# Gate products of a feed-forward block: five of eight blocks in two halves of 224 rows instead of 336 + 112, and an earlier table load

## Chip, cores, metric

The kernel runs on all 8 cores of one Trainium2 chip, each core on its own four batch elements, with no exchange between cores. The metric is the device time of the slowest core, in microseconds (us).

## The reference, cut to what matters

```
x   : 32 x 112 x 256        ctx : 32 x 375 x 256      (per core: 4 elements)
x   = x + cross_attention(layernorm(x), ctx)           # 16 heads of 64, keys/values from layernorm(ctx)
f   = layernorm(x)                                     # 448 rows per core, 256 wide
g   = silu((f @ w1.T) * s1) * ((f @ w2.T) * s2)        # 256 -> 1024, "gate blocks"
h   = gelu((g @ h1.T) * t1)                            # 1024 -> 1024, stage M
h   = gelu((h @ h2.T) * t2)                            # 1024 -> 1024, stage N
out = x + (h @ w3.T) * s3                              # 1024 -> 256, stage F
```

w1, w2, h1, h2 and w3 are ternary. An activation is kept as two rounded parts (`_hi` and `_lo`), and each product is made with both, so one product of a 128-row slice of weights is two matmuls.

## The kernel before, in words

Every engine runs a stream written out by hand, and the engines wait on each other through semaphores. The attention of the four elements runs in eight groups. What the change touches is the seam between the last group and the feed-forward part, in `last_attention_and_first_products` (TensorE), with the matching code on ScalarE (`silu`, `gated_head`) and VectorE (`gated`, `gated_tail`, `look_late`).

A gate block m (0 to 7) has two units, `("G", m)` with w1 and `("H", m)` with w2: a unit is 128 outputs for all 448 rows of the core. It is made by two slices of weights (KC = 2) times two parts, so by 4 matmuls (line 843), each with its own load of 128x128 weights.

TensorE's order at the seam is: the attention's last outputs (`add_outputs`, line 627); then, while VectorE adds them to x (line 1302) and norms the last element's 112 rows (lines 1307 to 1314, `x_n`), the first 5 units for the other three elements' 336 rows; the transposes of the last element's rows (line 784); 2 more units for 336 rows; a wait for the last rows' `f_lo` (line 1320); the missing 112 rows of those 7 units; the other 9 units for 448 rows; and then stage M. Stage M makes its units 0 and 1 together, and their matmuls for slice k wait for gate block k (`hidden_ready`).

ScalarE rounds the last rows to `f_hi` (line 1040, `empty_rows`), loads the Silu table with a one-element activation (line 1116), and per block runs silu (line 1123) and the rounding to `a_hi` (line 1128). VectorE per block multiplies (`gated`, line 1463) and subtracts (`gated_tail`, `a_lo`, line 1468). `gate` and `full` have two buffers each. VectorE also looks through 10 pieces of the late weights for low bits (`look_late`, line 1326): one after gate block 5, one after block 7's product and before its subtraction, the rest later; stage N's code path hangs on the result, through unit `("Z", 1)`.

PSUM has 8 banks of 512 columns. Each unit has one bank, taken in turn, and `open_ff` waits until the bank's reader before is done.

Of the kernel before, what the change touches and what calls it, by code (L numbers as in the profile page):

```python
# [7 lines left out]
ALU = mybir.AluOpType  # L8
# [13 lines left out]
P = 128  # L22
# [22 lines left out]
FF_COLS = sum(W_COLS.values())  # L45
EARLY = W_FIRST["h2"]
LOOK = 1024
LOOKS_AFTER = (5, 7)
EARLY_LOOKS = EARLY // LOOK
LATE_LOOKS = (FF_COLS - EARLY) // LOOK  # L50
WARM_UPS, WARM_UPS_BETWEEN = 16, 3
# [25 lines left out]
LOOKS_BEHIND = {4: 2, 5: 2, 6: 2}  # L77
VECTOR_LOOK_AT = 6
FIRST_KEYS = GROUP + 2
COPY, COPY_LANES = 512, 3  # L80
LOAD, LOAD_LANES = 1024, 2

# [72 lines left out]
def readers(unit):  # L155

    return {"X": "AD", "L": "A", "Q": "A", "K": "A", "V": "A", "S": "R", "P": "O", "QK": "E", "W": "Y", "T": "AD", "Z": "D",
            "G": "A", "H": "D", "M": "A", "N": "A", "F": "D"}[unit[0]]


def frees(unit):

    return "A" if unit[0] == "X" else readers(unit)[-1]
# [12 lines left out]
def slot_bank(g, n):  # L176

    return RINGS + 2 * (g % SLOTS) + n


def banks_of(user):

    if user in PROLOGUE:
        return [PROLOGUE.index(user) % 8]
    if user in RING:
        return [RING.index(user) % RINGS]
    if user[0] == "QK":
        return [slot_bank(user[1], n) for n in range(2)]
    if user[0] == "S":
        return [slot_bank(PAIRS_OF[user[1] + 1][2], 0)]  # L190
    if user[0] == "X":
        return [slot_bank(PAIRS_OF[2 * user[1] - 1][2], user[2])]
    if user == ("Z", 0):
        return [slot_bank(FINAL[0] - 1, 0)]
    if user == ("W", E - 1):
        return [slot_bank(FINAL[1] + 1, 1)]
    if user == ("T", E - 1):
        return [slot_bank(FINAL[1], 1)]
    if user == ("T", E - 2):
        return [slot_bank(FINAL[1] + 1, 0)]  # L200
    if user[0] == "W":
        return [slot_bank(PAIRS_OF[2 * user[1] + 3][0], 0)]
    if user[0] == "T":
        return [slot_bank(PAIRS_OF[user[1] + 6][0], 1)]
    return [FF_BANKS[FF_UNITS.index(user) % 8]]


FF_BANKS = (banks_of(("T", E - 2)) + banks_of(("S", GROUPS - 1)) + banks_of(("P", GROUPS - 1))
            + [slot_bank(FINAL[0], 0), slot_bank(FINAL[1], 0), slot_bank(FINAL[0], 1)] + banks_of(("W", E - 1)) + banks_of(("T", E - 1)))
assert sorted(FF_BANKS) == list(range(8))  # L210


def user_before(user, bank):

    earlier = [u for u in USERS[:USERS.index(user)] if bank in banks_of(u)]
    return earlier[-1] if earlier else None
# [78 lines left out]
def program(nc, io, out):  # L295
    ff_copy = nc.dram_tensor("ff_copy", [P, FF_COLS], F32, kind="Internal").ap()
    with ExitStack() as ctx:
# [170 lines left out]
        def wait_ready(eng, unit):  # L468
            eng.wait_ge(unit_ready, PLACE[unit] + 1)

        def wait_emptied(eng, unit, engine):
            eng.wait_ge(emptied[engine], count(engine, unit))

        def bank(unit):
            return banks[:, banks_of(unit)[0], :]

        def last_den_bank(n):
            return banks[:, slot_bank(FINAL[n], 0), 0:NQ]
# [6 lines left out]
        with nc.Block() as block:  # L485
# [121 lines left out]
            def _(pe):  # L607
# [184 lines left out]
                    nc.tensor.matmul(ps[0:1, 0:1], low_seen[:, i:i + 1], ones[:, 0:1], start=True, stop=True).then_inc(unit_ready, 1)  # L792

                def open_ff(unit):
                    n = FF_UNITS.index(unit)
                    if n < 3 or n in (6, 7):
                        before = [("T", E - 2), ("S", GROUPS - 1), ("P", GROUPS - 1), None, None, None, ("W", E - 1), ("T", E - 1)][n]
                        wait_emptied(pe, before, frees(before))
                    elif n < 5:
                        pe.wait_ge(last_rden, n - 2)  # L800
                    elif n == 5:
                        pe.wait_ge(last_normed, 1)
                    else:
                        before = FF_UNITS[n - 8]
                        wait_emptied(pe, before, readers(before))
                    return bank(unit)

                def group(t):
                    if t:
# [30 lines left out]

                def passes(ps, w, part, k, m, cols, first, last, w_of, x_of):
                    for i in range(2):
                        made = nc.tensor.matmul(ps[:, cols], w_of(w[:, k, m * P:(m + 1) * P]), x_of(part[i][:, k, cols]),  # L843
                                                start=first and i == 0, stop=last and i == 1)
                    return made

                def last_attention_and_first_products(exact):
                    w_of, x_of = views(exact)
                    e = E - 1
                    opened = {}  # L850

                    def gate_unit(unit, cols):
                        if unit not in opened:
                            opened[unit] = open_ff(unit)
                        for k in range(KC):
                            made = passes(opened[unit], w1 if unit[0] == "G" else w2, fT, k, unit[1], cols, k == 0,
                                          k == KC - 1, w_of, x_of)
                        return made

                    gates = FF_UNITS[:2 * HC]  # L860
                    before, now = slice(0, EARLY_ROWS), slice(EARLY_ROWS, ROWS)
                    sum_rows(GROUPS - 1)
                    for n in range(2):
                        last_dens(n)
                    pv(GROUPS - 1)
                    for n in range(2):
                        last_values(n)
                    transpose_rows(e - 1)
                    open_banks(("W", e))
                    pe.wait_ge(o_split, GROUPS - 1)  # L870
                    add_outputs(e, range(GROUP))
                    pe.wait_ge(o_split, GROUPS)
                    add_outputs(e, range(GROUP, PAIRS - LAST_PAIRS))
                    for n in range(2):
                        pe.wait_ge(last_split, n + 1)
                        add_outputs(e, [PAIRS - LAST_PAIRS + n])
                    for u in gates[0:5]:
                        gate_unit(u, before)
                    transpose_rows(e)
                    for u in gates[5:7]:  # L880
                        gate_unit(u, before)
                    wait_emptied(pe, ("T", e), "D")
                    for n, u in enumerate(gates):
                        gate_unit(u, now if n < 7 else slice(0, ROWS)).then_inc(unit_ready, 1)

                    hidden("M", h1, act_a, GATED, w_of, x_of)

                def hidden(name, w, part, ready, w_of, x_of):

                    for ms in [(0, 1)] + [(m,) for m in range(2, HC)]:  # L890
                        if name == "M" and ms == (HC - 2,):
                            sum_low_bits(1)
                        ps = [open_ff((name, m)) for m in ms]
                        for k in range(HC):
                            if ms[0] == 0:
                                pe.wait_ge(hidden_ready, ready + k + 1)
                            for i, m in enumerate(ms):
                                made = passes(ps[i], w, part, k, m, slice(0, ROWS), k == 0, k == HC - 1, w_of, x_of)
                                if k == HC - 1:
                                    made.then_inc(unit_ready, 1)  # L900

# [70 lines left out]
            def _(act):  # L972
# [138 lines left out]
                for n in range(2):  # L1111
                    last_head_of_o(n)
                empty_rows(E - 2)
                empty_rows(E - 1)

                nc.scalar.activation(q_w[0:1, 0:1], q_w[0:1, 0:1], ACT.Silu)

                def silu(m):
                    wait_ready(act, ("G", m))

                    if m >= 2:
                        wait_emptied(act, ("H", m - 2), "D")
                    nc.scalar.activation(gate[:, m % 2, :], bank(("G", m))[:, 0:ROWS], ACT.Silu,
                                         scale=s1[:, m:m + 1]).then_inc(act_emptied, 1)

                def gated_head(m):
                    wait_emptied(act, ("H", m), "D")
# [20 lines left out]
            def _(dve):  # L1148
# [308 lines left out]
                def gated(m):  # L1457
                    wait_ready(dve, ("H", m))
                    wait_emptied(dve, ("G", m), "A")

                    if m >= 2:
                        dve.wait_ge(hidden_ready, GATED + m - 1)
                    nc.vector.scalar_tensor_tensor(out=full[:, m % 2, :], in0=bank(("H", m))[:, 0:ROWS], scalar=s2[:, m:m + 1],
                                                   in1=gate[:, m % 2, :], op0=ALU.mult, op1=ALU.mult).then_inc(dve_emptied, 1)

                def gated_tail(m):
                    dve.wait_ge(gated_heads, m + 1)
# [5 lines left out]
                for m in range(1, HC):  # L1473
                    gated(m)
                    gated_tail(m - 1)
                    if m in LOOKS_AFTER:
                        look_late(LOOKS_AFTER.index(m))
                gated_tail(HC - 1)
                for n in range(2, 6):
                    look_late(n)  # L1480
                for name, dst, stage in (("M", act_b, 0), ("N", act_a, 1)):
# [65 lines left out]
```

## Time and profile before

| | |
|---|---|
| device time, median of 3 runs | 230.52 us |
| lowest of them | 230.06 us |
| span of the profiled execution, slowest core | 227.9 us |
| spans of the 8 cores | 225.8 to 227.9 us |
| TensorE busy | 219.6 us (96% of the span) |
| VectorE busy | 170.3 us (75%) |
| ScalarE busy | 109.0 us (48%) |

The span runs from the first to the last instruction of one profiled execution on its slowest core; the profile has no further time for that execution, and the median of the runs lies 2.6 us above the span. A busy TensorE is not TensorE at its peak, since matmuls overlap: what counts is how far apart their starts are.

### The profile page before, as it was taken

To read this page: it belongs to the slowest core of one execution; us is meant where nothing else is said; L and a number is where in the kernel's file an instruction comes from. 1 tells how busy PE (TensorE), PEld (TensorE's weight loads), DVE (VectorE), ACT (ScalarE), POOL (GpSimd) and SP (SyncE) were. 2 spreads that over 40 slices of the span, in tenths; PEclk is the share of its full clock that TensorE was granted. 3 is DMA by queue.
4 is the path that set the end of the run, shared out by engine and by line. 5 is a ranking of instruction groups with operands and counts; after the bars stand their busy time and mean duration, and the time that the engine had idled before them with its cause. 6 is when DMAs were issued, how large, how long until landed. Compare 5 with 4: busy or idle time off the path is not lost.

```text
span 227.9 us, 5298 instructions; the slowest of 8 cores (225.8 to 227.9 us)
## 1 busy us (share of the span) xinstructions
PE 219.6 (96%) x2172; PEld 201.2 (88%) x2172; DVE 170.3 (75%) x358; ACT 109.0 (48%) x195; POOL 15.2 (7%) x50
## 2 busy tenths in 40 slices
PE   7799999999999999999999999999999999999990
PEld 7688899898898898998998988999999899999990
DVE  2999999999948999949899599758999731333242
ACT  2578687644525626487485694138642121212200
POOL 3000600000820031000000000000000000000000
PEclk9999999999999999999999999999999999999998
DMA  5999867777757677757887400999000000000002
GB/s 114 268 348 322 231 124 156 158 147 158 130 119 270 202 239 210 220 133 160 166 151 163 124 4 13 265 303 322 24 0 0 3 0 0 0 0 3 0 20 67
DMA packets 13097, 30.40 MB, mean 133 GB/s; under 512 B 1424, under 2 KB 2960, under 8 KB 12816
## 3 DMA queue, kind: packets, MB, share of 16 engines
q1 hardware_dynamic: 12672, 29.68, 50.8%
q8 instruction: 19, 0.31, 0.6%
q10 hardware_dynamic: 400, 0.36, 0.5%
q14 instruction: 6, 0.05, 0.1%
HBM read 29.58 MB, written 11.99 MB: 182 GB/s over the span
## 4 chain that ended last, share of the span: by engine, by line
PE 88%; DVE 7%; DMA 1%; issue 1%; ACT 0%; DVEq 0%; ACTq 0%
PE banks L627 35%; PE banks L843 28%; PE banks L711 9%; PE banks L742 8%; PE banks L909 3%; DMA ctx_in<-in_ctx_dram 1%; PE banks L635 1%; PE banks L729 1%; DVE wkv_lo L1365 1%; DVE x_n L1216 1%; DVE x_stats L1204 1%; PE banks L761 1%; PE banks L752 1%; PE banks L784 0%; DVE stats L1155 0%
## 5 line engine op out<-in xcount | busy, mean ns | idle before, releaser
L1140 ACT ACTIVATE full<-banks,smalls 128x448 f32<-128x448 f32 x16 | 10.0, 635 | 39.3 <-PE banks L843 39.3
L1035 ACT ACTIVATE probs<-banks 128x672 f32<-128x672 f32 x32 | 20.9, 734 | 11.6 <-PE banks L711 11.6
L1255 DVE RECIPROCAL oT<-banks 128x448 f32<-128x448 f32 (+1 forms) x8 | 22.2, 2774 | 1.7 <-PE banks L729 1.7
L843 PE MATMUL banks<-b_lo,h 128*128 128x448 f32 x64 | 23.4, 365 | 0.0
L843 PE MATMUL banks<-b_hi,h 128*128 128x448 f32 x64 | 23.4, 365 | 0.0
L843 PE MATMUL banks<-a_hi,ff_early 128*128 128x448 f32 x64 | 23.3, 364 | 0.0
L843 PE MATMUL banks<-a_lo,ff_early 128*128 128x448 f32 x64 | 23.2, 362 | 0.0
L990 ACT COPY keys<-banks 128x375 f32<-128x375 f32 x32 | 15.1, 474 | 16.9 <-PE banks L627 16.8
L711 PE MATMUL banks<-q_full,keys 64*64 64x112 f32 x768 | 21.3, 260 | 0.0
L994 ACT COPY v<-banks 128x512 f32<-128x512 f32 x24 | 14.1, 588 | 13.7 <-PE banks L627 13.7
L711 PEld LDWEIGHTS banks<-q_full,keys 64*64 64x64 f32 x768 | 18.9, 133 | 2.0 <-issue 0.6
L627 PE MATMUL banks<-ctxT_hi,wkv_hi 128*128 128x376 f32 x60 | 20.4, 340 | 0.1
L627 PE MATMUL banks<-ctxT_lo,wkv_hi 128*128 128x376 f32 x60 | 20.1, 335 | 0.0
L627 PE MATMUL banks<-ctxT_hi,wkv_lo 128*128 128x376 f32 x60 | 20.1, 335 | 0.0
L627 PE MATMUL banks<-wkv_hi,ctxT_hi 128*128 128x512 f32 x48 | 19.5, 407 | 0.0
L742 PEld LDWEIGHTS banks<-probs,v 128*64 128x64 f32 x360 | 17.4, 136 | 1.9 <-issue 1.7
L742 PE MATMUL banks<-probs,v 128*64 128x112 f32 x360 | 19.1, 261 | 0.0
L627 PE MATMUL banks<-wkv_hi,ctxT_lo 128*128 128x512 f32 x48 | 18.8, 391 | 0.0
L627 PE MATMUL banks<-wkv_lo,ctxT_hi 128*128 128x512 f32 x48 | 18.7, 390 | 0.0
L1486 DVE CAST a_hi<-full 128x448 fp32r<-128x448 f32 x8 | 3.1, 393 | 17.6 <-ACT full L1140 17.6
L1223 DVE TENSOR_SCALAR probs<-probs 128x672 f32<-128x672 f32 x32 | 14.8, 505 | 0.9 <-ACT probs L1035 0.2
L843 PE MATMUL banks<-f_hi,ff_early 128*128 128x448 f32 (+2 forms) x46 | 14.0, 323 | 0.0
(177 smaller groups left out, 488.9 us busy)
## 6 DMA issues: line engine op xcount, KB each, us to landing
ff_copy<-in_ff_dram SPq DMA_DIRECT2D x44, 256.0 KB, 5.1
ff_early<-ff_copy SPq DMA_DIRECT2D x12, 512.0 KB, 5.0
h<-ff_copy SPq DMA_DIRECT2D x8, 512.0 KB, 9.7
ctx_in<-in_ctx_dram SPq DMA_DIRECT2D x3, 384.0 KB, 13.0
raw_q<-in_wq_dram SPq DMA_DIRECT2D x4, 256.0 KB, 9.0
raw_o<-in_wo_dram SPq DMA_DIRECT2D x1, 1024.0 KB, 13.0
w<-ff_copy SPq DMA_DIRECT2D x1, 1024.0 KB, 15.8
raw_kv_K<-in_wkv_K_dram SPq DMA_DIRECT2D x3, 256.0 KB, 8.7
```

The source lines that it names most:

```text
L627: last = nc.tensor.matmul(out, a, b, start=start and n == 0, stop=stop and n == len(passes) - 1)
L711: last = nc.tensor.matmul(banks[first:first + HALF, slot_bank(g, h), c * NQ:(c + 1) * NQ], keys[rows, m, c * SP_ + first:c * SP_ + first + ...
L742: last = nc.tensor.matmul(ps[h * D:(h + 1) * D, n * NQ:(n + 1) * NQ], v[0:KEYS_IN[c], c, 2 * (g % PAIRS) + h, :], probs[0:KEYS_IN[c], g % ...
L843: made = nc.tensor.matmul(ps[:, cols], w_of(w[:, k, m * P:(m + 1) * P]), x_of(part[i][:, k, cols]), start=first and i == 0, stop=last and ...
L909: made = nc.tensor.matmul(ps[r][0:NQ, 0:DIM], x_of(act_a[i][:, k, r * NQ:(r + 1) * NQ]), w_of(w3_tile[:, k, :]), start=k + i == 0, stop=k ...
L990: nc.scalar.copy(keys[:, m, 0:SK], bank(("K", e, m))[:, 0:SK]).then_inc(act_emptied, 1)
L994: nc.scalar.copy(v[:, c, 8 * half:8 * half + 8, :], bank(("V", e, half, c))[0:SP_, :].rearrange("p (h d) -> p h d", d=D)).then_inc(act_emp ...
L1035: nc.scalar.activation(probs[:, g % PROBS].rearrange("p h c n -> p h (c n)"), banks[0:SP_, first:first + 2, 0:SC * NQ], ACT.Exp).then_inc( ...
L1140: nc.scalar.activation(full[:, m % 2, :], bank((name, m))[:, 0:ROWS], ACT.Gelu, scale=s[:, m:m + 1]).then_inc(act_emptied, 1)
L1223: nc.vector.tensor_scalar(p, p, float(np.exp(-CLIP)), float(np.exp(CLIP)), ALU.max, ALU.min).then_inc(clipped, 1)
L1255: nc.vector.reciprocal(rden[:, cols], bank(("S", t))[:, cols]).then_inc(rden_ready, 1)
L1486: nc.vector.tensor_copy(dst[0][:, m, :], full[:, m % 2, :]).then_inc(hidden_heads, 1)
```

## The change

Gate blocks 0 to 4 (`SPLIT = 5`, 10 units) are made in two halves of 224 rows (`HALF_ROWS`), elements 0 and 1 first and elements 2 and 3 later. Seven of the ten early halves stand before the last rows' transposes (`UNITS_BEFORE_LAST_ROWS`) and three behind; then come all ten late halves, and then the 6 units of blocks 5 to 7 for 448 rows. The early halves of G and H of a block share one bank (columns 0 to 223 and 224 to 447), and the late halves share another. For four blocks the two banks are neighbours, and silu and the multiplication read both with one instruction; for block 4 they use two instructions of 224. Silu of a split block waits for H, not G. Late halves of blocks 3 and 4 and the whole units wait for banks of earlier blocks. ScalarE's one-element Silu, and so the table's load, comes ahead of the rounding of the last rows. The look after block 7's product moves behind block 7's subtraction.

```diff
-LOOKS_AFTER = (5, 7)
+LOOKS_AFTER = (5, HC)
+SPLIT = 5
+HALF_ROWS = ROWS // 2
+UNITS_BEFORE_LAST_ROWS = 7
...
+GATE_BANKS = [[DEN_1, T_LAST], [T_ROWS, W_OUT], [S_SUMS, P_VALUES], [VALUES_0, DEN_1], [DEN_0, T_LAST]]
+WHOLE_BANKS = [T_ROWS, W_OUT, S_SUMS, P_VALUES, DEN_0, T_LAST, VALUES_0, DEN_1]
+WHOLE_UNITS = FF_UNITS[2 * SPLIT:]
+FF_BANKS_OF = {(g, m): GATE_BANKS[m] for m in range(SPLIT) for g in "GH"}
+FF_BANKS_OF.update({u: [WHOLE_BANKS[n % 8]] for n, u in enumerate(WHOLE_UNITS)})
...
+        def gate_banks(unit):
+            if unit[1] >= SPLIT:
+                return [bank(unit)[:, 0:ROWS]]
+            first, then = banks_of(unit)
+            cols = slice(0, HALF_ROWS) if unit[0] == "G" else slice(HALF_ROWS, ROWS)
+            if then == first + 1:
+                return [banks[:, first:then + 1, cols]]
+            return [banks[:, first, cols], banks[:, then, cols]]
...
+                def open_gates_early(m):
+                    if m == 0:
+                        pe.wait_ge(last_rden, 2)
+                    if m == 1:
+                        wait_emptied(pe, ("T", E - 2), frees(("T", E - 2)))
+                    if m == 2:
+                        wait_emptied(pe, ("S", GROUPS - 1), frees(("S", GROUPS - 1)))
+                    if m == 3:
+                        pe.wait_ge(last_normed, 1)
+                    if m == 4:
+                        pe.wait_ge(last_rden, 1)
+                def open_gates_late(m):
+                    if m == 0:
+                        wait_emptied(pe, ("T", E - 1), frees(("T", E - 1)))
+                    if m == 1:
+                        wait_emptied(pe, ("W", E - 1), frees(("W", E - 1)))
+                    if m == 2:
+                        wait_emptied(pe, ("P", GROUPS - 1), frees(("P", GROUPS - 1)))
+                    if m >= 3:
+                        wait_emptied(pe, ("H", 0), frees(("H", 0)))
...
-                    for u in gates[0:5]:
-                        gate_unit(u, before)
-                    transpose_rows(e)
-                    for u in gates[5:7]:
-                        gate_unit(u, before)
+                    wait_emptied(pe, ("T", e - 1), "D")
+                    for n, u in enumerate(halves):
+                        if n == UNITS_BEFORE_LAST_ROWS:
+                            transpose_rows(e)
+                        if u[0] == "G":
+                            open_gates_early(u[1])
+                        gate_half(u, 0)
                     wait_emptied(pe, ("T", e), "D")
-                    for n, u in enumerate(gates):
-                        gate_unit(u, now if n < 7 else slice(0, ROWS)).then_inc(unit_ready, 1)
+                    for u in halves:
+                        if u[0] == "G":
+                            open_gates_late(u[1])
+                        gate_half(u, 1).then_inc(unit_ready, 1)
+                    for u in FF_UNITS[2 * SPLIT:2 * HC]:
+                        gate_unit(u, open_ff(u)[:, 0:ROWS], slice(0, ROWS)).then_inc(unit_ready, 1)
...
                 empty_rows(E - 2)
+
+                nc.scalar.activation(q_w[0:1, 0:1], q_w[0:1, 0:1], ACT.Silu)
                 empty_rows(E - 1)
 
-                nc.scalar.activation(q_w[0:1, 0:1], q_w[0:1, 0:1], ACT.Silu)
-
                 def silu(m):
-                    wait_ready(act, ("G", m))
+                    wait_ready(act, ("H" if m < SPLIT else "G", m))
...
                 gated_tail(HC - 1)
+                look_late(LOOKS_AFTER.index(HC))
```

## Rows read from the trace of the kernel before

**Rows 1.** The page: span, TensorE's busy time, chain by engine.

```profile
span 227.9 us, 5298 instructions; the slowest of 8 cores (225.8 to 227.9 us)
...
PE 219.6 (96%) x2172; PEld 201.2 (88%) x2172; DVE 170.3 (75%) x358; ACT 109.0 (48%) x195; POOL 15.2 (7%) x50
...
PE 88%; DVE 7%; DMA 1%; issue 1%; ACT 0%; DVEq 0%; ACTq 0%
```

**Rows 2.** The chain that ended last: start, length, what, how many.

```profile
67.94 0.66 PE banks L635 x6
...
150.69 0.42 DVE x_n L1314
...
151.25 0.38 PE banks L784 x2
151.63 30.78 PE banks L843 x168
182.41 0.12 PE banks L792 x2
...
215.09 7.54 PE banks L909 x64
```

**Rows 3.** TensorE's timeline at the seam: start, length, instruction.

```profile
147.87 0.31 PE L843 MATMUL banks<-f_hi,ff_early 128*128 128x336 f32 x1
...
151.40 0.40 PE L843 MATMUL banks<-f_hi,ff_early 128*128 128x336 f32 x1
151.64 0.32 PE L843 MATMUL banks<-f_lo,ff_early 128*128 128x336 f32 x1
...
152.56 0.32 PE L843 MATMUL banks<-f_lo,ff_early 128*128 128x336 f32 x1
...
152.76 0.27 PE L843 MATMUL banks<-f_lo,ff_early 128*128 128x112 f32 x1
...
155.67 0.28 PE L843 MATMUL banks<-f_lo,ff_early 128*128 128x112 f32 x1
155.78 0.42 PE L843 MATMUL banks<-f_hi,ff_early 128*128 128x448 f32 x1
156.04 0.37 PE L843 MATMUL banks<-f_lo,ff_early 128*128 128x448 f32 x1
...
163.05 0.36 PE L843 MATMUL banks<-a_hi,ff_early 128*128 128x448 f32 x1
```

**Rows 4.** ScalarE's timeline at the seam.

```profile
151.67 0.35 ACT L1040 CAST f_hi<-banks 128x224 fp32r<-128x224 f32 x1 [5.42 <-PE banks L784]
152.03 1.28 ACT L1116 ACT_TABLE_LOAD   x1
...
153.44 1.39 ACT L1123 ACTIVATE gate<-banks,smalls 128x448 f32<-128x448 f32 x2
```

**Rows 5.** VectorE's timeline, from the last rows to stage M.

```profile
152.05 0.39 DVE L1320 TENSOR_TENSOR f_lo<-banks,f_hi 128x224 fp32r<-128x224 f32 x1 [0.94 <-ACT f_hi L1040]
154.19 1.44 DVE L1463 SCALAR_TENSOR_TENSOR full<-banks,smalls,gate 128x448 f32<-128x448 f32 x2 [1.75 <-PE banks L843]
...
156.29 0.69 DVE L1463 SCALAR_TENSOR_TENSOR full<-banks,smalls,gate 128x448 f32<-128x448 f32 x1
...
158.99 0.68 DVE L1463 SCALAR_TENSOR_TENSOR full<-banks,smalls,gate 128x448 f32<-128x448 f32 x1
...
166.20 0.61 DVE L1468 TENSOR_TENSOR a_lo<-full,a_hi 128x448 fp32r<-128x448 f32 x1
166.73 4.59 DVE L1326 TENSOR_REDUCE low_parts<-h 128x1 f32<-128x1024 uint16 x4
```

**Rows 6.** VectorE in stage M: the low bits' sum, and a cast that had to wait.

```profile
178.63 0.16 DVE L1353 TENSOR_REDUCE low_seen<-low_parts 128x1 f32<-128x10 f32 x1
...
179.91 0.39 DVE L1486 CAST b_hi<-full 128x448 fp32r<-128x448 f32 x1 [0.17 <-ACT full L1140]
```

**Rows 7.** Windows: stretch, busy by engine, granted clock, DMA share, GB/s.

```profile
151.60:156.20 4.60, 4.60 (x39) 4.59 (x38) 2.29 (x4) 4.28 (x8) 0.00 (x0) 1.00 1.01 312
```

More of the change, by code:

```diff
@@ L204, in banks_of @@
         return [slot_bank(PAIRS_OF[user[1] + 6][0], 1)]
[L205 to L210, printed above, removed]
+    return FF_BANKS_OF[user]
+T_ROWS, S_SUMS, P_VALUES, W_OUT, T_LAST = (banks_of(u)[0] for u in (
+    ("T", E - 2), ("S", GROUPS - 1), ("P", GROUPS - 1), ("W", E - 1), ("T", E - 1)))
+DEN_0, DEN_1, VALUES_0 = slot_bank(FINAL[0], 0), slot_bank(FINAL[1], 0), slot_bank(FINAL[0], 1)
+assert sorted((T_ROWS, S_SUMS, P_VALUES, W_OUT, T_LAST, DEN_0, DEN_1, VALUES_0)) == list(range(8))
+GATE_BANKS = [[DEN_1, T_LAST], [T_ROWS, W_OUT], [S_SUMS, P_VALUES], [VALUES_0, DEN_1], [DEN_0, T_LAST]]
+assert len(GATE_BANKS) == SPLIT and all(first + 1 == then for first, then in GATE_BANKS[:-1])
+WHOLE_BANKS = [T_ROWS, W_OUT, S_SUMS, P_VALUES, DEN_0, T_LAST, VALUES_0, DEN_1]
+WHOLE_UNITS = FF_UNITS[2 * SPLIT:]
+FF_BANKS_OF = {(g, m): GATE_BANKS[m] for m in range(SPLIT) for g in "GH"}
+FF_BANKS_OF.update({u: [WHOLE_BANKS[n % 8]] for n, u in enumerate(WHOLE_UNITS)})
 def user_before(user, bank):
@@ L475, in bank, with bank_of_whole, gate_rows @@
             return banks[:, banks_of(unit)[0], :]
+        def bank_of_whole(unit):
+            return banks_of(unit)[0]
+        def gate_banks(unit):
[6 more added lines that the diff above has]
+            return [banks[:, first, cols], banks[:, then, cols]]
+        def gate_rows(part, unit):
+            if unit[1] >= SPLIT:
+                return [part]
+            first, then = banks_of(unit)
+            halves = part.rearrange("p (h n) -> p h n", h=2)
+            return [halves] if then == first + 1 else [halves[:, 0, :], halves[:, 1, :]]
         def last_den_bank(n):
@@ L794, in open_ff @@
                 def open_ff(unit):
[L795 to L801, printed above, removed]
-                        pe.wait_ge(last_normed, 1)
[L803 to L806, printed above, removed]
+                    b = bank_of_whole(unit)
+                    before = user_before(unit, b)
+                    wait_emptied(pe, before, frees(before))
+                    return banks[:, b, :]
+                def open_gates_early(m):
[6 more added lines that the diff above has]
+                    if m == 3:
+                        pe.wait_ge(last_normed, 1)
+                    if m == 4:
[9 more added lines that the diff above has]
+                        wait_emptied(pe, ("H", 0), frees(("H", 0)))
                 def group(t):
@@ L842, in passes @@
                     for i in range(2):
-                        made = nc.tensor.matmul(ps[:, cols], w_of(w[:, k, m * P:(m + 1) * P]), x_of(part[i][:, k, cols]),
+                        made = nc.tensor.matmul(ps, w_of(w[:, k, m * P:(m + 1) * P]), x_of(part[i][:, k, cols]),
                                                 start=first and i == 0, stop=last and i == 1)
@@ L849, in last_attention_and_first_products, with gate_unit, gate_half @@
                     e = E - 1
[L850 to L854, printed above, removed]
+                    def gate_unit(unit, out, cols):
+                        w = w1 if unit[0] == "G" else w2
                         for k in range(KC):
-                            made = passes(opened[unit], w1 if unit[0] == "G" else w2, fT, k, unit[1], cols, k == 0,
-                                          k == KC - 1, w_of, x_of)
-                        return made
-                    gates = FF_UNITS[:2 * HC]
-                    before, now = slice(0, EARLY_ROWS), slice(EARLY_ROWS, ROWS)
+                            made = passes(out, w, fT, k, unit[1], cols, k == 0, k == KC - 1, w_of, x_of)
+                        return made
+                    def gate_half(unit, half):
+                        cols = slice(half * HALF_ROWS, (half + 1) * HALF_ROWS)
+                        place = slice(0, HALF_ROWS) if unit[0] == "G" else slice(HALF_ROWS, ROWS)
+                        return gate_unit(unit, banks[:, GATE_BANKS[unit[1]][half], place], cols)
+                    halves = FF_UNITS[:2 * SPLIT]
                     sum_rows(GROUPS - 1)
@@ L897, in hidden @@
                             for i, m in enumerate(ms):
-                                made = passes(ps[i], w, part, k, m, slice(0, ROWS), k == 0, k == HC - 1, w_of, x_of)
+                                made = passes(ps[i][:, 0:ROWS], w, part, k, m, slice(0, ROWS), k == 0, k == HC - 1, w_of, x_of)
                                 if k == HC - 1:
@@ L1113, in _ @@
                 empty_rows(E - 2)
+                nc.scalar.activation(q_w[0:1, 0:1], q_w[0:1, 0:1], ACT.Silu)
                 empty_rows(E - 1)
-                nc.scalar.activation(q_w[0:1, 0:1], q_w[0:1, 0:1], ACT.Silu)
                 def silu(m):
-                    wait_ready(act, ("G", m))
+                    wait_ready(act, ("H" if m < SPLIT else "G", m))
                     if m >= 2:
                         wait_emptied(act, ("H", m - 2), "D")
-                    nc.scalar.activation(gate[:, m % 2, :], bank(("G", m))[:, 0:ROWS], ACT.Silu,
-                                         scale=s1[:, m:m + 1]).then_inc(act_emptied, 1)
+                    for part, scores in zip(gate_rows(gate[:, m % 2, :], ("G", m)), gate_banks(("G", m))):
+                        last = nc.scalar.activation(part, scores, ACT.Silu, scale=s1[:, m:m + 1])
+                    last.then_inc(act_emptied, 1)
                 def gated_head(m):
@@ L1462, in gated @@
                         dve.wait_ge(hidden_ready, GATED + m - 1)
-                    nc.vector.scalar_tensor_tensor(out=full[:, m % 2, :], in0=bank(("H", m))[:, 0:ROWS], scalar=s2[:, m:m + 1],
-                                                   in1=gate[:, m % 2, :], op0=ALU.mult, op1=ALU.mult).then_inc(dve_emptied, 1)
+                    for part, scores, gates in zip(gate_rows(full[:, m % 2, :], ("H", m)), gate_banks(("H", m)),
+                                                   gate_rows(gate[:, m % 2, :], ("H", m))):
+                        last = nc.vector.scalar_tensor_tensor(out=part, in0=scores, scalar=s2[:, m:m + 1], in1=gates,
+                                                              op0=ALU.mult, op1=ALU.mult)
+                    last.then_inc(dve_emptied, 1)
                 def gated_tail(m):
```

## The prediction

> **What bounds the kernel now.** I read the page first: TensorE is busy 96% of the span and holds 88% of the chain that ended last [rows 1]. The reader should take from this that only what moves TensorE's starts can move the end. Next the chain in order of time, around the seam where the change lies: `x_n` of the last rows ends at 151.11, the transposes start at 151.25, and from there on the chain is TensorE alone, through L843 and L909 [rows 2]. So there are two things to price: how long TensorE takes from 151.25 until stage M starts at 163.05, which is 11.80 us, and whether anything in stage M waits for the gate blocks. Third, TensorE's timeline there, for the distance between starts (the pitch) by width [rows 3]:
>
> - 448 rows: 156.04 to 163.05 over 35 matmuls, 0.200 us
> - 336 rows: 151.64 to 152.56 over 6, 0.153 us
> - 112 rows: 152.76 to 155.67 over 26, 0.112 us
>
> A third of the columns of 336 costs nearly three quarters of the time. Three pieces of 112 would cost 0.336; the short matmul hardly pays. The granted clock was 1.00 in this stretch, the 2.4 GHz level, after unbroken work [rows 7]. Last, ScalarE and VectorE, for when blocks are ready and banks come free [rows 4, 5].
>
> **The price of 224 rows** is not in the trace. From above, the nearest row is the 256-column matmul of L909 with 112 weight columns: 7.54 / 64 = 0.118 [rows 2]. From below, the step from 448 to 336 (0.047 for 112 columns) carried on gives 0.153 - 0.047 = 0.106; but the 112-row matmul did not go below 0.112 with the same 128x128 weights, and the 128-column transposes, 0.66 / 6 = 0.110 [rows 2], stand at the same level although they are wider. So something that doesn't depend on the moving columns holds the pitch at about 0.11, and 224 columns lie just under it. I take 0.112, with bounds 0.106 and 0.118.
>
> The Trainium skill has a rule for each half of this, in TensorE: Matmul & The Clock Gate. Its section Back-to-back issue gap gives N / 2.4 + 2.5 ns, which is 0.096 us for 224, as an estimate; its section LDWEIGHTS (loading the stationary operand) gives weight columns / 1.2, or 0.107 us for 128 columns, whatever is moved. By the first rule the sum below would gain another 0.8 us; by it the 112-row matmul should have taken 0.049, and the row shows 0.112, so in this stage the second rule is the one that the trace agrees with.
>
> **TensorE's sum.** Before: 7 units x 4 x 336 rows, 7 x 4 x 112 and 9 x 4 x 448: 28 + 28 + 36 = 92 matmuls. After: 10 x 4 x 2 = 80 of 224 rows and 6 x 4 = 24 of 448.
>
> Ahead of the transposes stood 5 units: 20 x 0.153 = 3.06, from 147.87 to 150.94, 0.31 before the transposes. Now 7 early halves: 28 x 0.112 = 3.14, until 151.01 (at 0.118: 151.17). `x_n` is still what ends last, the transposes still start at 151.25, and these 28 matmuls are covered. The cover is worth 0.24; beyond it each further 0.01 us of pitch costs 0.28.
>
> From the transposes' start: 0.15 for them (151.25 to 151.40), then the first product, which took 0.24 in place of 0.153 [rows 3] and so 0.20 at the new width, 11 more early ones (1.23), 40 late ones (4.48), the first of 448, 0.26 as at 155.78 [rows 3], and 23 more (4.60): 10.92 against 11.80. **Gain 0.88**; with 0.118 for the 51 that aren't first 0.57, with 0.106 about 1.19.
>
> **The late half's start.** It comes at 152.83. It waits for `f_lo`, which starts at 152.05 and ends at 152.44 [rows 5]: no stall, 0.4 spare, as the transposes and ScalarE's rounding behind them haven't moved.
>
> **New waits on banks.** The late half of G3 reuses block 0's early bank and waits for `gated(0)`. H0 is complete about 153.9 (152.83, 7 pitches, and 0.28 for the last one to end); silu takes 0.70 (two in 1.39 [rows 4]) and the product 0.72 (two in 1.44 [rows 5]): free at 155.4. G3 is due at 152.83 + 24 x 0.112 = 155.52. Spare: 0.1. Queued behind this wait are all matmuls that follow. G7 reuses a bank of block 4. VectorE's pace was 1.35 per block (156.29 to 158.99 for two [rows 5]); `gated(1)` starts about 155.55 after silu(1), `gated(2)` 157.0, `gated(4)` 159.7; it is two instructions of 224, priced at 2 x 0.39 = 0.78 by the 224-wide `f_lo` [rows 5] against 0.68 whole, so free at 160.5. G7 is due at 157.31 + 0.26 + 15 x 0.200 = 160.57. Spare again 0.1. Bounds for the two together: 0 and 0.3 us; I take 0.1, since both are computed to be just in time and a semaphore's way isn't in my sum. The 224-wide instructions on ScalarE (0.35 each [rows 4]) add about 0.1 in block 4 only, beside VectorE, which sets the pace. A satisfied wait costs nothing: in before, the units of 336 rows each began with one too, without a longer step.
>
> **Stage M's supply.** M starts near 162.2. Its matmuls for k = 7 are due 28 x 0.200 later, 167.8. Before, `a_lo` of block 7 ended at 166.81, due 168.65. Now VectorE runs 0.7 later from `gated(2)` on and 0.1 more after block 4, but the look of 1.15 (four in 4.59 [rows 5]) has gone behind it: 166.81 + 0.8 - 1.15 = 166.5. Spare 1.3, so the moved look pays for the later start; without it the spare would be about 0.15. What is queued behind: five looks instead of four, ending about 172.2 instead of 171.3, so the first casts of stage M's outputs come 0.9 later. VectorE had caught up with ScalarE by 179.91, where it waits again, and the low bits' sum at 178.63 [rows 6] would come near 179.6; unit Z, which reads it, is due some 0.9 earlier than its 182.41 of before [rows 2], 181.5. Spare enough. Stage M's banks are read 8 units before they are wanted. Cost 0.
>
> **The table load.** It took 1.28 at 152.03, and silu(0) began right behind it, at 153.44 [rows 4]. Now ScalarE does it in the 5.42 us in which it waited for the transposes. Gain on TensorE's chain 0: silu(0) can't start before 153.9 any more, as it waits for H0's late half. If the load stayed where it was, it would end 0.4 before that. It costs nothing unless it ran beyond 151.67.
>
> **Sum:** -0.88 + 0.1 = -0.8 on the span of 227.9, giving 227.1; with the 2.6 between span and median, **229.7 us**, from 229.3 (0.106, no stall) to 230.3 (0.118, 0.3 of stall). About 2% (4.6 us) is what a measurement of this kernel can tell from no change, so this is forecast as no change.
>
> **Rivals.**
>
> - *The banks set the pace.* If reading two banks with one instruction costs 0.1 more per block on each of ScalarE and VectorE, or the handovers do, `gated(0)` comes 0.1 late and `gated(4)` 0.5 late: TensorE stalls 0.5 before G7 and the gain falls to 0.4, 230.1; at 0.9 it is gone, 230.5. For: both spares are 0.1. Against: ScalarE and VectorE read as many columns as before. Chance 0.15.
> - *A short matmul is dear* (the slower side). Place: all 80 halves. The 112-row matmul costs 1.0 ns per column, the 256-column one 0.46. If the level at 112 is a rate that holds below 256 columns, 224 rows cost 0.224: the 28 covered ones then end at 154.14 and put the transposes off by 2.9, and the other 52 cost 5.8 more; with the gain taken off, 238.4. A price halfway between 112 and 336 rows, 0.133, gives 0.4 + 1.1 - 0.8, so 231.2. It decides from a pitch of 0.125 on, where the gain is spent. Against: the transposes of 128 columns at 0.110, no dearer than 112. Chance 0.08, half of it beyond 2%.
> - *The columns alone set the price*, as in the skill's first rule. Worked out from rows, the slope of 0.42 ns per column taken on without its fixed part, 224 rows would cost 0.094 and the sum gains 0.9 more: 228.8. Against it is the 112-row level. Chance 0.04.
> - *It doesn't do what it says.* TensorE's order is written out, so the halves can't fail to appear; only the table load could come back before the first silu, and by the above that moves nothing. No chance of its own.
>
> **How the numbers follow.** The forecast has 0.73. With the banks' case (0.15) it covers 229.3 to 230.5. To these I add the runs' own scatter, 230.06 to 230.52 before, and the milder half of the dear matmul: range 229.0 to 231.3, which leaves out about 0.08 for the remaining cases and somewhat more for scatter. Faster by over 2%: 0.01. Slower by over 2%: 0.05. Within: 0.94.
>
> **What the profile after would show.** Right: starts of 128x224 matmuls 0.112 apart; transposes at the same distance behind `x_n`; stage M 10.9 to 11.1 after the transposes' start; silu(0) right behind H0's late half; the table load inside ScalarE's long wait; no gap between M's matmuls. Wrong: a gap at G3's late half or before G7, released by VectorE's L1463 counterpart (the banks), transposes started by TensorE and not by `x_n` (a dear pitch), or a gap in M before k = 5 to 7 (supply).

## The result, and the profile after

The changed kernel took 229.19 us (median of 20 runs) against 230.04 us for the kernel before (20 runs) in the same comparison. The ratio is 0.9967, with a 95% interval of 0.9955 to 0.9978: 0.76 us faster, between 0.5 and 1.0. Two of the 20 runs of the kernel before took 257 and 258 us; some runs of the kernels below are that slow, with a lower granted clock on the cores of a die, and the ratios leave them out. Forecast were 0.8 us less, 229.7 for a kernel of 230.5. The gain is a third of a percent, far under the 2% from which a difference counts here, so it is no change, as forecast; that the seam became shorter is read from the traces.

The page and the chain of the changed kernel (start, length, what, how many). L891, L815, L823 and L965 are the L843, L784, L792 and L909 of before.

```profile
span 227.3 us, 5326 instructions; the slowest of 8 cores (225.3 to 227.3 us)
...
149.57 3.12 PE banks L891 x28
152.69 0.10 issue
152.79 0.38 PE banks L815 x2
153.17 29.91 PE banks L891 x172
183.08 0.12 PE banks L823 x2
183.20 32.56 PE banks L891 x160
215.76 7.54 PE banks L965 x64
```

Read it against [rows 2]. The stretch behind the transposes, which holds the gate blocks and the first 96 matmuls of stage M, is 29.91 us long; it was 30.78: 0.87 less. The last stage, 7.54, is as long as before. The 160 matmuls between them (the last 32 of stage M and the 128 of stage N) take 32.56, as before:

```profile
182.53 32.56 PE banks L843 x160
```

The spans themselves (227.9 and 227.3) are no measure of the change. The profiled core of the changed kernel comes to its first gate matmul 1.54 us later than that of the kernel before (149.41 against 147.87), and that start differs from core to core: 147.2 to 148.6 in the kernel before, 147.5 to 149.5 now. The distance from the transposes to stage M does not: it is 11.79 to 11.80 us on all eight cores before, and 10.91 to 10.94 now.

TensorE's timeline at the seam of the changed kernel answers to [rows 3].

```profile
149.41 0.26 PE L891 MATMUL banks<-f_hi,ff_early 128*128 128x224 f32 x1
149.51 0.28 PE L891 MATMUL banks<-f_lo,ff_early 128*128 128x224 f32 x1
...
152.42 0.27 PE L891 MATMUL banks<-f_lo,ff_early 128*128 128x224 f32 x1
152.79 0.38 PE L815 MATMUL banks<-ident,x_n 112*128 112x112 f32 x2
152.94 0.35 PE L891 MATMUL banks<-f_hi,ff_early 128*128 128x224 f32 x1
153.13 0.28 PE L891 MATMUL banks<-f_lo,ff_early 128*128 128x224 f32 x1
...
154.36 0.28 PE L891 MATMUL banks<-f_hi,ff_early 128*128 128x224 f32 x1
...
157.04 0.30 PE L891 MATMUL banks<-f_hi,ff_early 128*128 128x224 f32 x1
157.18 0.27 PE L891 MATMUL banks<-f_lo,ff_early 128*128 128x224 f32 x1
...
158.86 0.37 PE L891 MATMUL banks<-f_hi,ff_early 128*128 128x448 f32 x1
...
162.07 0.41 PE L891 MATMUL banks<-f_hi,ff_early 128*128 128x448 f32 x1
162.32 0.36 PE L891 MATMUL banks<-f_lo,ff_early 128*128 128x448 f32 x1
...
163.72 0.36 PE L891 MATMUL banks<-a_hi,ff_early 128*128 128x448 f32 x1
```

Three readings. The pitch (the distance from start to start) of 224 rows is (152.42 - 149.51) / 26 = 0.112 us. From the first gate matmul to the transposes it is 3.38 us, as in before (147.87 to 151.25): the seven early halves fit under the norm. From the transposes to stage M it is 163.72 - 152.79 = 10.93 us, where it was 11.80.

ScalarE and VectorE of the changed kernel (one fence for each) answer to [rows 4] and [rows 5].

```profile
147.77 1.28 ACT L1171 ACT_TABLE_LOAD   x1
...
153.21 0.34 ACT L1096 CAST f_hi<-banks 128x224 fp32r<-128x224 f32 x1 [3.94 <-PE banks L815]
155.45 0.64 ACT L1180 ACTIVATE gate<-banks,smalls 128x448 f32<-128x448 f32 x1 [1.90 <-PE banks L891]
...
166.94 0.57 ACT L1185 CAST a_hi<-full 128x448 fp32r<-128x448 f32 x1 [0.78 <-DVE full L1522]
```

```profile
153.59 0.39 DVE L1377 TENSOR_TENSOR f_lo<-banks,f_hi 128x224 fp32r<-128x224 f32 x1 [0.94 <-ACT f_hi L1096]
156.23 0.68 DVE L1522 SCALAR_TENSOR_TENSOR full<-banks,smalls,gate 128x448 f32<-128x448 f32 x1 [2.25 <-ACT gate L1180]
...
161.14 0.81 DVE L1522 SCALAR_TENSOR_TENSOR full<-banks,smalls,gate 128x224 f32<-128x224 f32 x2
...
166.82 1.34 DVE L1528 TENSOR_TENSOR a_lo<-full,a_hi 128x448 fp32r<-128x448 f32 x2
168.08 5.72 DVE L1383 TENSOR_REDUCE low_parts<-h 128x1 f32<-128x1024 uint16 x5
```

The table's load now lies in ScalarE's wait for the transposes, and silu(0), at 155.45, waits for TensorE and not for the table. Block 0 is free at 156.23 + 0.68 = 156.91, and G3's late half starts at 157.04; block 4 is free at 161.95, and G7 starts at 162.07. Both start on time by the pitch. The matmul behind each of them comes 0.14 and 0.25 later instead of 0.112 and 0.200: so much, 0.08 us in all, is what the new bank waits seem to cost. One instruction over two banks takes 0.68 us, no more than over one; two of 224 take 0.81.

### The profile page after: what moved, and what is told of

Read it like the earlier page. It is cut to its first block, busy times and chain, and to the rows that moved or that the text cites. A ratio compares the mean times of both kernels' runs of the same rounds, so it can differ in the third digit from the quotient of the medians.

```text
span 227.3 us, 5326 instructions; the slowest of 8 cores (225.3 to 227.3 us)
## 1 busy us (share of the span) xinstructions
PE 219.4 (96%) x2184; PEld 200.7 (88%) x2184; DVE 170.8 (75%) x359; ACT 109.1 (48%) x196; POOL 15.2 (7%) x50
## 4 chain that ended last, share of the span: by engine, by line
PE 90%; DVE 6%; DMA 2%; issue 1%; ACT 0%; DVEq 0%; ACTq 0%
PE banks L658 36%; PE banks L891 29%; PE banks L742 9%; PE banks L773 8%; PE banks L965 3%; DMA ctx_in<-in_ctx_dram 2%; PE banks L666 1%; PE banks L760 1%; DVE wkv_lo L1422 1%; DVE x_n L1273 1%; DVE x_stats L1261 1%; PE banks L783 1%; PE banks L792 1%; PE banks L815 0%; DVE stats L1212 0%
## 5 line engine op out<-in xcount | busy, mean ns | idle before, releaser
L891 PE MATMUL banks<-b_lo,h 128*128 128x448 f32 x64 | 23.4, 365 | 0.0
L891 PE MATMUL banks<-b_hi,h 128*128 128x448 f32 x64 | 23.4, 365 | 0.0
L891 PE MATMUL banks<-a_hi,ff_early 128*128 128x448 f32 x64 | 23.3, 364 | 0.0
L891 PE MATMUL banks<-a_lo,ff_early 128*128 128x448 f32 x64 | 23.2, 362 | 0.0
L891 PE MATMUL banks<-f_hi,ff_early 128*128 128x224 f32 (+1 forms) x52 | 13.5, 297 | 0.0
```

Source lines behind the costliest of these rows:

```text
L891: made = nc.tensor.matmul(ps, w_of(w[:, k, m * P:(m + 1) * P]), x_of(part[i][:, k, cols]), start=first and i == 0, stop=last and i == 1)
```

## The experiments

Theory: the gain is TensorE's own work at the seam (104 matmuls instead of 92, but cheaper ones), and neither the table's load nor the moved look adds to it; VectorE stands 0.1 us away from stopping TensorE. Rivals: the load or the look carries the gain; the bank waits have room; the price of a short matmul goes by its columns. All ratios are to the kernel before on the same chip, with a 95% interval behind them. I give the seam (transposes to stage M) and the whole (first gate matmul to stage M), which in the changed kernel are 10.93 and 163.72 - 149.41 = 14.31 us, and before 11.80 and 15.18.

**The parts, one at a time.**

```diff
 (table_only: kernel before)
                 empty_rows(E - 2)
+                nc.scalar.activation(q_w[0:1, 0:1], q_w[0:1, 0:1], ACT.Silu)
                 empty_rows(E - 1)
-                nc.scalar.activation(q_w[0:1, 0:1], q_w[0:1, 0:1], ACT.Silu)
 (halves_only: changed kernel; the load back as above, and)
-LOOKS_AFTER = (5, HC)
+LOOKS_AFTER = (5, 7)
-                look_late(LOOKS_AFTER.index(HC))
```

> The kernel before with the Silu table's load alone moved ahead of the last rows' rounding. My theory: nothing on TensorE's chain changes, ratio 1.000 (within 0.001), the seam from the transposes' start to stage M stays 11.80 us, silu(0) starts about 0.1 us earlier. Rival, that the load was part of the gain: ratio 0.998 or lower and a shorter seam.

Measured: 1.0007 (0.9994 to 1.0019); seam 151.76 to 163.56, 11.80 us.

> The changed kernel with the table's load put back behind the rounding and the moved look put back ahead of block 7's subtraction, so that only the halves are left. My theory: the whole gain stays, ratio 0.9965 (0.9955 to 0.998), seam 10.93 us, table loaded some 0.3 us before H0 is complete; the spare time of block 7's rounded pair falls from 1.1 us to nearly nothing, a stall of at most 0.1 us before k = 7. Rival, that the moved look or load carries the gain: ratio 1.000 or a gap of 0.5 us or more in stage M.

Measured: 0.9961 (0.9948 to 0.9974); seam 152.18 to 163.11, 10.93 us. The rows that show how near the old places come to hurting, ScalarE's and then VectorE's:

```profile
152.97 1.28 ACT L1172 ACT_TABLE_LOAD   x1
```

```profile
166.75 1.21 DVE L1383 TENSOR_REDUCE low_parts<-h 128x1 f32<-128x1024 uint16 x1
167.88 0.61 DVE L1528 TENSOR_TENSOR a_lo<-full,a_hi 128x448 fp32r<-128x448 f32 x1
```

Block 7's pair is ready at 168.49 and due 28 x 0.200 behind 163.11, at 168.71: 0.2 us to spare and no stop. So the halves are all of the gain that these runs can show, and the other two edits buy only room.

**Where the early halves stand.**

```diff
-UNITS_BEFORE_LAST_ROWS = 7
+UNITS_BEFORE_LAST_ROWS = 8        (units8; 6 in units6)
```

> The changed kernel with 6 early halves ahead of the transposes. My theory: the transposes start at the same distance behind the norm, with 0.7 us of idle TensorE ahead of them, and the unit that moved behind them costs its 0.45 us: seam 11.37 us, ratio to before about 0.9985. Rival, if the last rows' rounding and not TensorE set the seam: no change against the changed kernel.

Measured: 0.9983 (0.9969 to 0.9998); seam 151.72 to 163.10, 11.38 us, whole 14.75.

> The changed kernel with 8 early halves ahead of the transposes instead of 7. My theory: the wait for the last rows' norm vanishes (8 x 4 x 0.112 = 3.58 us of cover against 3.38), transposes about 0.2 us later, but 2 early units behind them end before the rounded rows are there, 1.2 to 1.3 us after the transposes' start, a stall of about 0.2; end of the seam 0.0 to 0.15 us earlier than in the changed kernel, ratio to before 0.996. Rival, if TensorE's wait for the norm were the cost: 0.24 us gained in full.

Measured: 0.9967 (0.9955 to 0.9979); whole 149.13 to 163.44, 14.31 us, as in the changed kernel. TensorE's rows:

```profile
152.59 0.28 PE L891 MATMUL banks<-f_lo,ff_early 128*128 128x224 f32 x1
152.70 0.36 PE L815 MATMUL banks<-ident,x_n 112*128 112x112 f32 x2
...
153.69 0.27 PE L891 MATMUL banks<-f_lo,ff_early 128*128 128x224 f32 x1
154.01 0.34 PE L891 MATMUL banks<-f_hi,ff_early 128*128 128x224 f32 x1
154.19 0.28 PE L891 MATMUL banks<-f_lo,ff_early 128*128 128x224 f32 x1
```

The wait for the norm is gone: the transposes follow at once. What was won there is lost at 153.69, where TensorE waits 0.2 us for the rounded rows, and in the 0.07 by which the first matmul behind a wait is slower. The wait was not removed but moved.

**Four blocks instead of five.**

```diff
-SPLIT = 5
+SPLIT = 4
...
-WHOLE_BANKS = [T_ROWS, W_OUT, S_SUMS, P_VALUES, DEN_0, T_LAST, VALUES_0, DEN_1]
+WHOLE_BANKS = [DEN_0, T_LAST, T_ROWS, W_OUT, S_SUMS, P_VALUES, VALUES_0, DEN_1]
...
+                    pe.wait_ge(last_rden, 1)     (ahead of the whole units)
```

> The changed kernel with four split blocks instead of five (whole units' banks put in another order). TensorE's own work falls by 16 x 0.112 less, 8 x 0.200 more, so 0.19 us. My theory: with 7 early halves ahead of the transposes only one stands behind them, it ends 0.65 us after their start, and TensorE waits for the last rows' rounding until about 1.25 after it: seam 11.3 us, some 0.4 longer than with five. Rival, that fewer halves are simply cheaper: seam 10.7 us.

Measured: 0.9979 (0.9969 to 0.9990); seam 151.73 to 163.15, 11.42 us, 0.49 longer.

```profile
152.29 0.27 PE L891 MATMUL banks<-f_lo,ff_early 128*128 128x224 f32 x1
153.06 0.34 PE L891 MATMUL banks<-f_hi,ff_early 128*128 128x224 f32 x1 [0.50 <-DVE f_lo L1378]
```

The late half starts 1.33 us behind the transposes, with the rounded rows as its releaser. Fewer halves are cheaper for TensorE and dearer for the kernel: eight early halves do not fill the time until the last rows are there, and ten do. Six split blocks were not run.

**How near VectorE is.** In two_reads each split block is read with two instructions. In late_product and late_product2 one more look of 1.15 us stands ahead of block 0's product, in the first into a new tile, in the second into a column that exists.

```diff
 (two_reads)
-            if then == first + 1:
-                return [banks[:, first:then + 1, cols]]
...
 (late_product2; late_product writes to spare, a new tile sb("spare", [P, 1]) ahead of early)
+                wait_ready(dve, ("H", 0))
+                wait_emptied(dve, ("G", 0), "A")
+                nc.vector.tensor_reduce(low_seen[:, 1:2], early[:, 0:LOOK]..., ALU.max)
                 gated(0)
```

> The changed kernel, but silu and the product read every split block with two instructions of 224 rows instead of one over two banks; TensorE's instructions are the same. By my sum VectorE's spare ahead of G3's late half and G7 is 0.1 us. Theory: gated(0) ends 0.27 us later, TensorE waits about 0.15 at G3's late half and 0.3 to 0.5 more before G7, seam 11.3 to 11.5 us. Rival, that the bank waits have room to spare: seam 10.93 us, no change.

Measured: 0.9987 (0.9969 to 1.0004); seam 153.09 to 164.53, 11.44 us. TensorE's rows at G3's late half and at G7:

```profile
157.23 0.27 PE L889 MATMUL banks<-f_lo,ff_early 128*128 128x224 f32 x1
157.54 0.37 PE L889 MATMUL banks<-f_hi,ff_early 128*128 128x224 f32 x1
157.75 0.28 PE L889 MATMUL banks<-f_lo,ff_early 128*128 128x224 f32 x1
...
162.44 0.37 PE L889 MATMUL banks<-f_lo,ff_early 128*128 128x448 f32 x1
162.82 0.47 PE L889 MATMUL banks<-f_hi,ff_early 128*128 128x448 f32 x1
163.13 0.37 PE L889 MATMUL banks<-f_lo,ff_early 128*128 128x448 f32 x1
```

TensorE stops in both places, for 0.2 us each, and each time its next start is 0.1 late. This is the rival of the banks, made to happen: 0.51 us of the 0.87 is gone.

> The changed kernel with one extra look of 1.15 us on VectorE between block 0's silu and its product; TensorE and ScalarE unchanged. Theory: TensorE stops at G3's late half for about 1.0 us (1.15 less the spare of 0.1), and only there; seam 11.95 us, so that the whole gain is gone, ratio to before about 1.001. Rival, that the spare is larger: a smaller stop by as much.

Measured: 1.0107 (1.0074 to 1.0140, from three runs), so 0.010 more than expected. The stop was there, but first gate matmul to stage M took 15.50 us, stage M up to unit Z 20.00 instead of 19.36, and the 160 matmuls behind Z 33.24 instead of 32.56: each 448-row matmul there started 0.004 to 0.007 us further behind the one ahead of it. Whether that came from the stop or from the new tile, the next run tells, which has the look without the tile:

> The changed kernel with the same extra look of 1.15 us ahead of block 0's product as in late_product, but written into a column that exists already, so that no tensor moves in SBUF. Theory: the stop at G3's late half is the same, 1.0 to 1.1 us, and the distance of 448-row matmuls is 0.200 us again; first early half to stage M 15.4 us, ratio to before 1.001. Rival, that the stop itself sets off the slower matmuls (0.208 us): ratio 1.010 again.

Measured: 1.0006 (0.9985 to 1.0027); whole 148.49 to 163.86, 15.37 us, stage M up to Z 19.37 and behind it 32.56 again. TensorE's row with its releaser:

```profile
156.00 0.27 PE L891 MATMUL banks<-f_lo,ff_early 128*128 128x224 f32 x1
157.17 0.37 PE L891 MATMUL banks<-f_hi,ff_early 128*128 128x224 f32 x1 [0.89 <-DVE full L1522]
```

Of 1.15 us put on VectorE, 1.06 arrive in the whole (15.37 - 14.31): the spare at G3 was 0.1. Between late_product and late_product2 the rows show 1.44 us of difference (0.13 in the whole, 0.63 and 0.68 behind it), and the ratios 2.3; the rest lies just within what three runs leave open.

**The price by width.** Cut at 256 rows instead of 224 (`CUT = 256`; G's early half in columns 0 to 255, H's from 256, always two reading instructions). It was run once, for its trace.

> The changed kernel with the five split blocks cut at 256 rows instead of 224 (256 early, 192 late, always two reading instructions). Measures the pitch by width at 128 weight columns. Theory, a floor of 0.112 us that columns do not lower: 192 rows 0.112 and 256 rows 0.118 to 0.120. Rival, price by columns: 192 rows under 0.105. Rival, a dearer rate below 256 columns: 192 rows above 224's 0.112. The seam is not the question here, as ScalarE and VectorE have more instructions: 11.4 us or more.

TensorE's rows, early and late:

```profile
148.07 0.28 PE L889 MATMUL banks<-f_lo,ff_early 128*128 128x256 f32 x1
...
151.02 0.28 PE L889 MATMUL banks<-f_lo,ff_early 128*128 128x256 f32 x1
...
151.69 0.28 PE L889 MATMUL banks<-f_lo,ff_early 128*128 128x256 f32 x1
...
152.87 0.28 PE L889 MATMUL banks<-f_lo,ff_early 128*128 128x256 f32 x1
...
155.08 0.28 PE L889 MATMUL banks<-f_lo,ff_early 128*128 128x192 f32 x1
...
155.53 0.27 PE L889 MATMUL banks<-f_lo,ff_early 128*128 128x192 f32 x1
```

192 rows: 0.45 / 4 = 0.112, the floor. 256 rows have two prices in this one trace: 2.95 / 26 = 0.1135 ahead of the transposes, below the 0.118 to 0.120 that I expected, and 1.18 / 10 = 0.118 behind them, as expected. The first is the same on all eight cores; the second is 0.117 to 0.118 on six and 0.113 to 0.114 on cores 1 and 7, and what makes the difference stays open. So 112, 192 and 224 rows cost the same, and 256 up to 5% more, against a linear price and against a dearer rate below 256. (By the 0.42 ns per column between 336 and 448 rows, 192 would cost 0.081.) The seam was 11.51 us, for the two reading instructions, as in two_reads.

**The slower 448-row matmuls.** Three runs of the changed kernel with only an unused tile added: 32 bytes ahead of the early weights (shifted), 64 bytes there (shifted64), 32 bytes ahead of everything (all_shifted).

```diff
+        spare = sb("spare", [P, 1])     ([P, 16] in shifted64; ahead of wkv_hi in all_shifted)
```

> The changed kernel with nothing changed but one unused tile of 32 bytes per partition ahead of the early weights, so that these and what lies over them start 32 bytes later. Theory, that the address is what made the 448-row matmuls slower in late_product: 0.208 us from start to start in stages M and N, ratio to before 1.005 (0.9967 plus 1.9 us). Rival, that it was the extra look or the stop: 0.200 us, ratio 0.9967.

> The changed kernel with an unused tile of 64 bytes per partition ahead of the early weights, in place of the 32 bytes of the run shifted. Theory, that only a start on an odd multiple of 32 bytes is dear: 448-row matmuls 0.200 us apart in stages M and N and ratio to before 0.9967. Rival, that any other place of these tensors is dear: 0.208 us and 1.002.

> The changed kernel with an unused tile of 32 bytes per partition ahead of all others, so that every tensor starts 32 bytes later and none moves against another. Theory, that it is the start of each tensor that counts: 448-row matmuls 0.208 us apart, ratio 1.002 or more, and other widths may follow. Rival, that only the distance between tensors counts: 0.200 us, ratio 0.9967.

| | ratio (95% interval) | the 160 matmuls behind Z | stage M starts to Z |
|---|---|---|---|
| changed kernel | 0.9967 (0.9955 to 0.9978) | 32.56 us | 19.36 us |
| shifted | 1.0017 (0.9998 to 1.0036) | 33.24 us | 19.79 us |
| shifted64 | 0.9994 (0.9977 to 1.0010) | 32.62 us | 19.62 us |
| all_shifted | 0.9973 (0.9960 to 0.9987) | 32.56 us | 19.37 us |

The row behind Z in shifted's chain, beside 32.56 above:

```profile
182.85 33.24 PE banks L892 x160
```

So it is neither the extra look nor the stop: 32 bytes that nobody uses cost 0.5%, more than the whole change gave. By start to start it is less than the 0.208 us of my expectations: in shifted's trace 0.2045 instead of 0.200 in stage M, and 0.2067 instead of 0.2025 in stage N (33.24 / 160 = 0.208, but 32.56 / 160 = 0.2035).

The cause stays open. all_shifted, where all tensors moved together and nothing changed, fits a distance between tensors, but stage N speaks against it: its operands moved neither in place nor against each other in shifted, and it is slower all the same. shifted64 fits neither expectation, with the matmuls behind Z nearly back and stage M not. And the addresses alone do not decide: the program places its tensors alike on all cores, yet stage M up to Z takes 20.00 us on seven cores of shifted and 19.79 on the profiled one, and 20.00 on three cores of shifted64 and 19.62 on five, where the changed kernel has 19.36 to 19.37 on all eight. What holds is that both kernels with the 32-byte tile, late_product and shifted, show 33.24 behind Z on all eight cores, on two chips.

## Why the prediction was right, point by point, and where its steps were off

- **The price of 224 rows**, taken as 0.112 between 0.106 and 0.118: measured 0.112. The reason given, a floor that doesn't depend on the columns, is borne out by 192 rows at 0.112. The upper bound, 0.118 from 256 columns with 112 weight columns, is also what 256 columns with 128 weight columns took behind the transposes of cut256; ahead of them they took 0.1135. The Trainium skill's rule in TensorE: Matmul & The Clock Gate, section LDWEIGHTS (loading the stationary operand), a load time that goes by weight columns alone (0.107 us for 128), agrees within 5% with the measured level of 0.112 at 112, 192 and 224 rows. No run varied the weight columns, so that their load is what makes the floor is not shown.
- **TensorE's sum**, 10.92 without stalls: 10.93 with them. The terms: late half 1.58 behind the transposes, measured 154.36 - 152.79 = 1.57. The first matmul of 448 rows was cheaper than taken (0.21 for 0.26), which hides over half of the stalls; that the sum fits to 0.01 is in part luck.
- **The cover**, 28 matmuls within 3.38: held, 3.38 again, and the transposes started behind `x_n` as before.
- **The bank waits**, spare of 0.1 in both places and 0.1 us taken: 0.08 paid. The spare at G3 is confirmed by late_product2 (1.15 in, 1.06 out), that at G7 by block 4, free at 161.95 for a start at 162.07, and by the stop in two_reads.
- **Stage M's supply**: block 7's pair came at 168.16, due 169.32, so 1.16 to spare for a forecast of 1.3. The term that was short is the moved look: taking it away gave 0.93 and not 1.15, since block 7's subtraction, at 168.16 - 0.61 = 167.55, then waited for ScalarE's rounding of the block, which ended at 167.51. VectorE's lateness ahead of it was 0.74, taken as 0.8. Neither reached the end. The low bits' sum came 1.97 ahead of Z (181.11 and 183.08), where 1.9 was forecast. The looks ended at 173.80, 10.08 behind stage M's start, and nobody on TensorE's chain waited.
- **The table load and the moved look**, cost and gain 0: confirmed by the two partial kernels.
- **The time itself**, 229.7: measured 229.19, 0.5 below. The gain was right (0.8 forecast, 0.76 measured, and 0.87 by the rows of the seam, where 0.88 - 0.1 was forecast); the time that it was taken from was not, since the forecast began at 230.52, the median of 3 runs, and the kernel before took 230.04 in the comparison.

What I had not foreseen lies outside the kernel's change: that an unused tile can cost as much as the change gains.

## What to carry to other kernels

When rows come late and a product has to be cut, cut it where both pieces lie on the matmul's flat price: here 112, 192 and 224 columns all cost 0.112 us with their own 128-column weights (256 cost 0.1135 to 0.118), so 336 + 112 costs 0.265 and 224 + 224 only 0.224, against 0.200 uncut. Count the pieces from the time to be covered (here until the rounded rows are there), not from the work saved: one block fewer cost 0.5 us, and moving a piece ahead of the wait only moved the wait. And give an engine that frees banks its spare before TensorE is packed tighter; 0.1 us is enough only as long as nobody adds an instruction.

## What the runs showed of the hardware that I had not expected

- 256 columns with 128 weight columns took 0.1135 us in one stretch of cut256 and 0.118 in the next, on six of eight cores; with 112 weight columns, the smaller load, they took 0.118 too [rows 2].
- 32 unused bytes per partition ahead of one group of tensors put the 448-row matmuls of stages M and N 0.004 us further apart (0.2045 and 0.2067 instead of 0.200 and 0.2025) at a granted clock of 1.00 in both stages, and left those of 224 and 256 rows alone (28 early halves 3.12 us, last stage 7.52); shifting all tensors by the same 32 bytes didn't. In stage M the slowdown differs between cores that run the same program.
- Behind a wait TensorE's second start comes late by 0.03 to 0.10 us more than the pitch (157.04 to 157.18 and 154.01 to 154.19 above, 157.54 to 157.75 in two_reads).
